# First layer's edge logits scattered into two dense tables in turn and joined by VectorE inside the attend

**Trace summary.** The page is one execution under the profiler, slowest core; times in us unless marked ns, Lnnn a source line. Parts: engine busy times, 40 slices in busy tenths (PEclk is TensorE's granted clock), DMA queues, the critical chain, the costliest instruction groups (busy, mean ns, idle before and its releaser), DMA issues.

```text
span 3610.8 us, 39491 instructions
## 1 busy us (share of the span) xinstructions
PE 2743.4 (76%) x12450; PEld 1962.5 (54%) x12450; DVE 2165.7 (60%) x5061; ACT 1348.4 (37%) x2276; POOL 727.5 (20%) x756
## 2 busy tenths in 40 slices
PE   6877777586866563548899998847885788887998
PEld 3422222273433221338799898843753454656998
DVE  7787777784444342548777877754855334666332
ACT  5854444360232221116555655531711110434110
POOL 1155555410476663110000000020000000000000
PEclk9999898897898786759999999978887789997999
DMA  9144444393455663036665665531000011000220
GB/s 284 60 130 129 133 130 127 108 310 120 124 166 151 134 142 88 1 121 245 229 212 174 230 226 200 202 127 71 1 14 12 31 40 66 1 14 28 105 79 21
DMA packets 96039, 432.14 MB, mean 120 GB/s; under 512 B 27119, under 2 KB 27375, under 8 KB 90495
## 3 DMA queue, kind: packets, MB, share of 16 engines
q1 hardware_dynamic: 50498, 266.56, 21.7%
q0 software_dynamic: 45296, 162.38, 16.1%
HBM read 376.84 MB, written 52.00 MB: 119 GB/s over the span
## 4 chain that ended last, share of the span: by engine, by line
PE 51%; DVE 12%; issue 12%; DMA 12%; POOL 8%; ACT 4%; SPq 0%; POOLq 0%; ACTq 0%; DVEq 0%
PE PS L827 10%; PE PS L1072 7%; PE PS L874 6%; DMA logits<-lgr,key 6%; PE PS L971 6%; PE PS L986 5%; POOL WB L646 4%; PE PS L973 2%; DMA WB<-src_rows,idx 2%; PE PS L860 2%; PE PS L989 2%; POOL logits L659 2%; PE PS L774 1%; PE PS L777 1%; DVE w2s L1967 1%
## 5 line engine op out<-in xcount | busy, mean ns | idle before, releaser
L795 PE MATMUL PS<-O,WB 125*128 x644 | 295.4, 600 | 154.9 <-ACT PS L1228 137.0
L827 PE MATMUL PS<-WB,XT 128*125 128x384 f32 (+1 forms) x1120 | 385.8, 507 | 33.7 <-DMA WB<-in_L_gnn_W 20.2
L971 PE MATMUL PS<-urowsT,w1s 128*128 128x384 f32 (+4 forms) x1164 | 360.2, 377 | 67.2 <-issue 55.4
L646 POOL DMA_INDIRECT WB<-src_rows,idx x322 | 313.9, 975 | 329.2 <-DVE idf L1567 126.7
L986 PE MATMUL PS<-hid,w2s 128*128 128x384 f32 (+3 forms) x1152 | 326.2, 356 | 0.5 <-DVE hid L1985 0.5
L827 PEld LDWEIGHTS PS<-WB,XT 128*125 128x125 f32 x1120 | 213.0, 191 | 199.2 <-issue 35.6
L874 PE MATMUL PS<-F,PT 125*125 125x96 f32 (+3 forms) x1500 | 293.7, 349 | 17.7 <-ACT PT L1262 8.2
L795 PEld LDWEIGHTS PS<-O,WB 125*128 125x128 f32 x644 | 134.9, 229 | 315.3 <-issue 283.2
L1687 DVE SCALAR_TENSOR_TENSOR WB<-PS,WB 128x776 f32<-128x776 f32 x161 | 155.7, 967 | 248.9 <-PE PS L795 248.2
L973 PE MATMUL PS<-urowsT,w1s 128*128 128x192 f32 (+4 forms) x1164 | 298.6, 257 | 0.0
L659 POOL DMA_INDIRECT logits<-lgr,key x242 | 240.9, 995 | 248.1 <-DMA logits<-lgr,key 136.9
(11 more groups left out here) (326 smaller groups left out, 4940.1 us busy)
## 6 DMA issues: line engine op xcount, KB each, us to landing
XN<-in_L_ffn_w SPq DMA_DIRECT2D x98, 769.0 KB, 4.2
PB<-in_L_ffn_w SPq DMA_DIRECT2D x97, 768.0 KB, 5.5
logits<-NEG SPq DMA_DIRECT2D x8, 1367.2 KB
WB<-logits SPq DMA_DIRECT2D x5, 2187.5 KB
WB<-targets SPq DMA_DIRECT2D x20, 512.0 KB, 4.9
slot_rows<-WB POOLq DMA_DIRECT2D x13, 768.0 KB, 30.0
slot_outs<-WB POOLq DMA_DIRECT2D x12, 768.0 KB, 55.0
C<-in_L_ffn_expert_w SPq DMA_DIRECT2D x8, 1152.0 KB, 5.3
```

What stands on the lines that cost most here:

```text
L646: pool.indirect_dma_start(out=gs[u], out_offset=None, in_=src_rows, in_offset=bass.IndirectOffsetOnAxis(ap=source[:, i:i + 1], axis=0)).th ...
L795: mm = pe.matmul(zw[i % 4][:, half, :], ohT[i % 2], O[0:R, bass.ds(c, 1), half * (GW // 2):(half + 1) * (GW // 2)] .rearrange("p o n -> p ...
L827: mm = pe.matmul(PS[0:R, 4 + g % 4, 0:hw], XT[:, k, t * R:(t + 1) * R], w[:, k, half * hw:(half + 1) * hw], start=(k == 0), stop=(k == kc ...
L971: pe.matmul(both(q % 2, columns), w1s[:, g % 2, 0, w:w + P], urowsT2[:, :, k * TU:k * TU + columns], start=k == 0, stop=False)
```

**Starting point.**

| | us |
|---|---|
| time, median of 3 runs | 3598.41 |
| lowest and highest | 3597.89, 3607.05 |
| profiled execution: its own time | 3612.64 |
| profiled execution: span | 3610.8 |
| VectorE busy | 2165.7 (60%) |
| TensorE busy | 2743.4 (76%) |
| GpSimd busy | 727.5 (20%) |
| share of the chain of waits in landings of the logits' scatters | 5.5% |

**Computes.**

```python
def gatv2(x, src, dst, Ws, bs, Wd, bd, attn):
    H, D = attn.shape
    fs = (x @ Ws + bs).reshape(-1, H, D)
    fd = (x @ Wd + bd).reshape(-1, H, D)
    e = jax.nn.leaky_relu(fs[src] + fd[dst], 0.2)
    logits = jnp.einsum('ehd,hd->eh', e, attn)
    m = jax.ops.segment_max(logits, dst, num_segments=N)
    ex = jnp.exp(logits - m[dst])
    denom = jax.ops.segment_sum(ex, dst, num_segments=N)
    alpha = ex / denom[dst]
    out = jax.ops.segment_sum(alpha[:, :, None] * fs[src], dst, num_segments=N)
    return jax.nn.elu(out)
```

**Modification.** The first convolution's logits of even tiles go to one table and those of odd tiles to a new one, so a scatter waits for the one two before it. Both are filled with -1e30 instead of zeros. The attend loads a tile of the first table whole and the other table's tile in pieces of 125 columns (CN, 0.5 MB each) through three buffers; VectorE joins each piece into the tile by a max: five joins ahead of the first unit, then one behind each of the first five units of a tile, for the next tile. The filling of the slot tables starts when sixteen units are masked instead of eight, the fourth linear's weights no longer wait for it, and the mask ends ahead of the blank rows' fill.

```diff
--- before.py
+++ after.py
@@ -37,7 +37,8 @@
 G2 = FC * D
 TU = 256
 NU = 8 + (2 * N - 8) // TU
-LOGITS0 = 16 * 2 * 10
+LOGITS0 = 16 * 2 * 18
+CN = 125
 SLOTS0 = 16 * (2 * NU + 1)
 SU = TU // P
 NP = (T - 1) * R + P
@@ -121,6 +122,8 @@
 
         src_rows = nc.dram_tensor("src_rows", [N, GW], F32, kind="Internal").ap()
         logits8 = nc.dram_tensor("logits8", [N * N + 1, 8], F32, kind="Internal").ap()
+        other8 = nc.dram_tensor("other8", [N * N + 1, 8], F32, kind="Internal").ap()
+        tables8 = [logits8, other8]
         logits1 = nc.dram_tensor("logits1", [N * N + 1, 1], F32, kind="Internal").ap()
         other1 = nc.dram_tensor("other1", [N * N + 1, 1], F32, kind="Internal").ap()
         tables1 = [logits1, other1]
@@ -249,6 +252,7 @@
         ltile = WB[0:R, 0:10000].rearrange("p (u n h) -> p u n h", u=2, h=8)
         ltile1 = WB[0:R, 0:2 * T * N].rearrange("p (k t n) -> p k t n", k=2, t=T)
         blank = WB[:, 10752:12288]
+        joint = [XTz[0:R, CN * 8 * b:CN * 8 * (b + 1)] for b in range(3)]
         wlin = [WB[:, 6144 * u:6144 * (u + 1)] for u in range(2)]
         TMP = W[:, :, :].rearrange("p a b -> p (a b)")[0:R, 0:1024]
         TMP2 = W[:, :, :].rearrange("p a b -> p (a b)")[0:R, 1024:2048]
@@ -338,7 +342,9 @@
         s_mul = sem("edge_products_ready")
         s_hd = sem("edge_head_sums_ready")
         s_lg = sem("edge_logits_ready")
-        s_sc = sem("edge_logits_scattered")
+        s_sc = [sem(f"head_logits_in_table{k}") for k in range(2)]
+        s_bt = [sem(f"other_logits{b}_loaded") for b in range(3)]
+        s_cmb = sem("logit_tables_joined")
         s_alt = [sem(f"edge_logits_in_table{k}") for k in range(2)]
         s_lt = [sem(f"logit_tile_loaded{u}") for u in range(2)]
         s_att = sem("attention_terms_ready")
@@ -462,13 +468,13 @@
                       .then_inc(s_par, 16)
 
             def fill_tables():
-                sp.wait_ge(s_zero, 1)
-                zeros = NEG[:, :, :].rearrange("p t n -> p (t n)")
-                flat8 = logits8[0:N * N].rearrange("n h -> (n h)").rearrange("(a p c) -> a p c", a=8, p=R)
-                for a, b in ((0, SPLIT), (SPLIT, R)):
-                    for k in range(8):
-                        sp.dma_start(flat8[k, a:b], zeros[a:b]).then_inc(s_zeroed, 16)
                 sp.wait_ge(s_low, 1)
+                low = C[:, :, :].rearrange("p t n -> p (t n)")
+                for table in tables8:
+                    flat8 = table[0:N * N].rearrange("n h -> (n h)").rearrange("(a p c) -> a p c", a=8, p=R)
+                    for a, b in ((0, SPLIT), (SPLIT, R)):
+                        for k in range(8):
+                            sp.dma_start(flat8[k, a:b], low[a:b]).then_inc(s_zeroed, 16)
                 for table in tables1:
                     flat1 = table[0:N * N].rearrange("(p b) h -> p (b h)", p=R)
                     for a, b in ((0, SPLIT), (SPLIT, R)):
@@ -515,7 +521,6 @@
                 else:
                     sp.wait_ge(s_out, units_before(g, ("table",)))
                     linear_weights(2)
-                    sp.wait_ge(s_zslots, SLOTS0)
                     linear_weights(3)
                 for t in range(T):
                     sp.wait_ge(s_frow, T * 2 * g + t + 1)
@@ -527,12 +532,21 @@
                     sp.wait_ge(s_idw, 32)
                 spread_targets(g)
                 if g == 0:
-                    sp.wait_ge(s_sc, 16 * ES)
+                    for k in range(2):
+                        sp.wait_ge(s_sc[k], 16 * ((ES + 1 - k) // 2))
+                    tiles = [x[0:N * N].rearrange("(t p n) h -> t p n h", t=T, p=R) for x in tables8]
                     for t in range(T):
                         if t >= 2:
                             sp.wait_ge(s_lm, 8 * (t - 1))
-                        tile = logits8[0:N * N].rearrange("(t p n) h -> t p n h", t=T, p=R)[t]
-                        in_two(lambda a, b: ltile[a:b, t % 2], lambda a, b: tile[a:b], s_lt[t % 2])
+                        in_two(lambda a, b: ltile[a:b, t % 2], lambda a, b: tiles[0][t, a:b], s_lt[t % 2])
+                        if t == 0:
+                            sp.wait_ge(s_blank, 1)
+                        for j in range(N // CN):
+                            q = N // CN * t + j
+                            wait(sp, s_cmb, q - 2)
+                            in_two(lambda a, b: joint[q % 3][a:b],
+                                   lambda a, b: tiles[1][t, a:b, CN * j:CN * (j + 1)].rearrange("p n h -> p (n h)"),
+                                   s_bt[q % 3])
                 else:
                     for k, table in enumerate(tables1):
                         sp.wait_ge(s_alt[k], 16 * ((ES + 1 - k) // 2))
@@ -651,8 +665,8 @@
 
                 pool.wait_ge(s_lg, ES * g + i + 1)
                 if g == 0:
-                    wait(pool, s_sc, 16 * i)
-                    table, done = logits8, s_sc
+                    wait(pool, s_sc[i % 2], 16 * (i // 2))
+                    table, done = tables8[i % 2], s_sc[i % 2]
                 else:
                     wait(pool, s_alt[i % 2], 16 * (i // 2))
                     table, done = tables1[i % 2], s_alt[i % 2]
@@ -673,13 +687,13 @@
                     if i >= LAG:
                         scatter(i - LAG, g)
 
+            pool.memset(C[:], NEGBIG).then_inc(s_low, 1)
             pool.memset(NEG[:], 0.0).then_inc(s_zero, 1)
-            pool.memset(C[:], NEGBIG).then_inc(s_low, 1)
             pool.wait_ge(s_mh, 1)
             rsqrt(0)
             edges(0)
             pool.wait_ge(s_blank, 1)
-            pool.wait_ge(s_lm, 8)
+            pool.wait_ge(s_lm, 16)
             for table, units in ((slot_rows, NU + 1), (slot_outs, NU)):
                 flat = table.rearrange("(a p b) d -> a p (b d)", a=units, p=P)
                 for a in range(units):
@@ -1649,7 +1663,7 @@
                 def finish(i):
                     u = i % EU
                     dve.wait_ge(s_hd, i + 1)
-                    wait(dve, s_sc, 16 * (i - 7))
+                    wait(dve, s_sc[i % 2], 16 * ((i - EU) // 2 + 1))
                     dve.scalar_tensor_tensor(out=lgr[:, u, :], in0=dots[:, u, :], scalar=0.8, in1=tails[i % 4],
                                              op0=ALU.mult, op1=ALU.add).then_inc(s_lg, 1)
 
@@ -1673,8 +1687,8 @@
                 finish(ES - 1)
                 counts_out()
                 mask_start()
+                mask_end(0)
                 dve.memset(blank, 0.0).then_inc(s_blank, 1)
-                mask_end(0)
 
             def second_edges():
 
@@ -1715,6 +1729,13 @@
                 units = T * h
                 place = unit_place(n)
 
+                def join(q):
+                    t, j = q // (N // CN), q % (N // CN)
+                    dve.wait_ge(s_lt[t % 2], 32 * (t // 2 + 1))
+                    dve.wait_ge(s_bt[q % 3], 32 * (q // 3 + 1))
+                    part = ltile[:, t % 2, CN * j:CN * (j + 1), :].rearrange("p n h -> p (n h)")
+                    dve.tensor_tensor(part, part, joint[q % 3], ALU.max).then_inc(s_cmb, 1)
+
                 def front(s):
 
                     head, t = place(s)
@@ -1727,7 +1748,10 @@
                     else:
                         wait(dve, s_tp, every + s - 3)
                         if n == 0:
-                            dve.wait_ge(s_lt[t % 2], 32 * (t // 2 + 1))
+                            if s == 0:
+                                for q in range(N // CN):
+                                    join(q)
+                            dve.wait_ge(s_cmb, N // CN * (t + 1))
                             src = ltile[:, t % 2, :, head]
                         else:
                             dve.wait_ge(s_lt[1], 32 * 4)
@@ -1736,6 +1760,8 @@
                     link(dve.tensor_tensor_reduce(out=w, in0=src, in1=NEG[0:R, t, :], scale=1.0, scalar=NEGBIG / 10,
                                                   op0=ALU.add, op1=ALU.max, accum_out=mx[:, r:r + 1]))
                     dve.tensor_scalar(nmx[:, r:r + 1], mx[:, r:r + 1], -1.0, None, ALU.mult).then_inc(s_lm, 1)
+                    if n == 0 and head < N // CN and t + 1 < T:
+                        join(N // CN * (t + 1) + head)
 
                 def back(s):
```

**After the run.** The kernel now needs 1.5% more time.

The changed kernel takes 3656.69 us (median of 8 runs, 3651.82 to 3665.78); the kernel before, beside it, 3604.44 us (8 runs). The ratio is 1.015, 95% interval 1.0134 to 1.0166: slower by 52 us. The profiled execution has a span of 3659.8 us, 49.0 us more than before.

The account below looks back on a forecast made before the run. The edge loop was taken as bound by the ring of VectorE, TensorE and ScalarE, the attend by VectorE. Terms -38 - 3 + 23 + 47 = +29 us, less overlap about +24, gave 3622 us, range 3598 to 3644.

Parts of the forecast that it names:

- The loop gains 38 us: First layer's edge loop: two tables lower the tile pitch from 3.28 towards 3.02 us, at best 42 us, 38 taken.
- The first unit gains 3 us: Between edge loop and attend: the first unit, at 728.54 us before, starts about 3 us earlier, behind mask work and five joins.
- Twenty joins inside the attend add 23 us: Attend, on VectorE: a join of 125x1000 costs 1.14 us, a third of the 3.42 us mask pass; twenty add 23.
- The stalls in front of the first joins add 47 us: Attend: tile loads come late for first joins; stalls of 5 us for tile 1 and 12, 15, 15 for tiles 2 to 4.
- Less some overlap: Whole sum: overlap of the terms takes the +29 us down to about +24 us.
- Nothing behind the attend: Layers after the attend: the prediction's sum has no term for them.
- The strongest rival forecast: Attend and loop: tile loads mostly hidden, stalls 15 us in all, loop gives its whole 42; about 3590 us; faster 0.19.

**Why the prediction was wrong.**

The forecast was 3622 us in a range of 3598 to 3644, slower by 24; the kernel takes 3656.69 and is slower by 52. The direction was right, and so was the mechanism (a shorter edge loop, paid for by joins and by waits for tile loads in the attend); the sum was too small. The step that failed is the term for those waits: 47 us put, 56.8 measured. To it come 5 us taken off for overlap without a row, and 10 us behind the attend that the sum did not have. A further 6 us lie in the starting point: the forecast added to 3598.41 us, and beside the changed kernel the kernel before takes 3604.44.

Main cause of the measured outcome: in the attend VectorE waits 55.2 us in all for the loads in front of the first joins of tiles 1 to 4, because a tile's load starts only when the tile before is used up and its first join comes one unit later (for tile 1, because its load stands in the queue behind the first tile's pieces); the joins' own work adds 22 us; against that stand 29 to 37 us gained in the edge loop.

With the joins three units later, and nothing else changed, the kernel took 3634.84 us and the stalls 30.7. With the two scattered tables and no join, which leaves out half of the edges, it took 3565.25 beside 3602.18 us, and its tile loads, again eight units ahead, cost 0.65 us between units. With the join and all logits scattered to one table it took 3706.4 us, with stalls of 55.9. With the slot tables' fills moved behind the attend the stalls were still 49.9. And the stalls are no matter of bandwidth alone: from 703 to 722 us, between two of them, the DMA engines were 33% busy.

- **The loop gains 38 us.** Right for the pair of traces: 36.8, by a pitch of 3.05 us ((662.9 - 174.8) / 160). The pitch of a stretch in which the wait in question did not bind (3.02 us) foretold the whole loop after. How slow the loop of before is was less sure: against the kernel that differs in the scatters alone the gain is 29.4.
- **The first unit gains 3 us.** Nearly: the stretch from the last head sum to it shrank by 1.7 us. Without the join it shrank by 12.2 (29.9 to 17.7), so the pieces, which could be loaded only after the mask, and five joins gave 10.5 us back.
- **Twenty joins inside the attend add 23 us.** Right: 22. A join took 1.20 us, not 1.14, and lengthened a unit by 1.11.
- **The stalls in front of the first joins add 47 us.** This is the mis-sized term: 55.2, and 1.6 on later pieces. I put 5, 12, 15 and 15 us for tiles 1 to 4 against the measured 10.1, 13.0, 15.0 and 17.1. More than half of the miss is tile 1, whose 5 us had no working: its load stands in the queue behind the first tile's pieces, which wait for joins, and was issued at 686.23 us, 4.9 us ahead of the first unit. For the others I took a weight load of 2304 KB (12.16 us) though the first join needs the tile and a piece, 2441 + 488 = 2930 KB. In proportion that is 15.5 us, less a unit of 1.9 makes 13.6; the stalls without the fills beside them, 13.1 to 13.6 us for tiles 2 to 4, agree. Four times 13.6 make 54, near the 55.2 in part by luck: it is too much for tile 1 and leaves out the fills' 5 us. A nearer row was there too, the landing of the tile's own load in the chain of before: 14.31 us for 2441 KB.

```profile
714.09 14.31 DMA WB<-logits
```

- **"Less some overlap", 5 us.** This had no row behind it, and no overlap came: the terms add up in the trace (1.1 - 36.8 - 1.7 + 79.4 = 42.0, and the second convolution's weights are loaded 42.05 us later).
- **Nothing behind the attend.** The sum had no term there, and the traces differ by 7.0 us more. The windows rows below, before and then after, start at the same step of the last graph layer and cover 50 us of an attend in code that the change leaves alone: the granted clock (after the busy times) is 0.83 in one and 0.73 in the other. The same steps are 41.0 us apart at its start (3101.27 and 3142.22) and 47.9 at its end (3179.78 and 3227.65).

```profile
3100.00:3150.00 50.00, 37.16 (x196) 31.76 (x195) 34.92 (x98) 30.91 (x56) 0.00 (x0) 0.83 0.00 1
```

```profile
3141.00:3191.00 50.00, 37.15 (x167) 32.39 (x166) 31.40 (x85) 27.25 (x49) 0.00 (x0) 0.73 0.00 0
```

From the load of the second convolution's weights to the end the eight traces took 2765.5 to 2782.5 us: those with one scattered table and no join 2769.1 to 2771.3, the changed kernel 2778.0, the one with the fills moved 2780.1, the one with the join alone 2782.5, the one with two tables and no join 2768.1 and the one with later joins 2765.5. The last has every table, fill and join of the changed kernel, so these 7 us are no fixed cost of the change. But one trace stands for each kernel, and the execution traced with later joins, 3625.85 us, was 9 below its median. The medians differ by 10 us more (52 less 42) than the pair of traces places ahead of the second convolution. Part of that is the trace compared with: the execution traced before took 3612.64 us, 8 above the median. In the kernel before with a spare table that is only filled (ratio 1.0009, interval 0.9996 to 1.0022), whose traced execution took 3606.68 us, the second convolution's weights were loaded at 833.62 us, 6 earlier; measured from there the changed kernel is 48.2 us later, and 4 of the 52 are left. The loop's gain, against that kernel's 519.7 us, is 32 us and not 37: a smaller gain, which the one trace at hand for the forecast could not show. The kernels with no join, with later joins and with the join alone have some 5, 8 and 12 us left by the same reckoning; what those are stays open. The order of mask and blank fill and the weights that no longer wait are in all of them and were not varied alone.

The strongest rival forecast, tile loads mostly hidden and the whole gain of the loop, was priced at 3590 us. It asked for stalls of 15 us in all. Three units more of lead took 24.5 us off the stalls, so by the same slope 15 us would have needed some six units of lead (an estimate); the code gave them one.

**What to carry to other kernels.**

When work is added in front of a consumer's first use of a buffer, count the lead anew: from the event that frees the buffer to the first instruction that now needs the data, against the load by its whole size, companions in the same queue included. Two buffers that were enough with eight units of lead are not with one, and the price comes once per refill. A serial wait can be priced from a stretch of the same loop in which it did not bind: here that stretch gave 3.02 us a tile and the changed loop took 3.05. But look at where the bill is paid before counting the gain.

**What the runs showed of the hardware.**

The granted clock of TensorE in the loop rose with the steadier work. Windows view (busy times of PE, PEld, DVE, ACT and POOL, each with its count, then granted clock, DMA share, GB/s), 200 to 650 us, of before (first trace) and, by hundreds, of after, 200 to 300 and 500 to 600 us; between them two steps of ten us of before:

```profile
200.00:650.00 450.00, 341.27 (x819) 126.94 (x817) 348.23 (x1021) 221.53 (x409) 263.85 (x270) 0.92 0.46 130
```

```profile
350.00:360.00 10.00, 5.10 (x13) 2.01 (x14) 5.74 (x18) 4.00 (x8) 4.88 (x6) 1.00 0.33 88
360.00:370.00 10.00, 8.72 (x18) 3.30 (x16) 6.97 (x21) 4.38 (x10) 6.67 (x7) 0.66 0.54 159
```

```profile
200.00:300.00 100.00, 77.46 (x196) 27.89 (x197) 84.31 (x247) 54.53 (x99) 64.30 (x66) 1.00 0.49 141
...
500.00:600.00 100.00, 77.24 (x196) 27.68 (x195) 83.84 (x246) 54.47 (x99) 63.93 (x66) 1.00 0.49 140
```

Before, with VectorE waiting up to 3.9 us for a product, TensorE stood at 2.4 GHz (a granted clock of 1.00) in 28 of the 45 steps of ten us and fell to 1.2 GHz in parts of the others, for a mean of 0.92: from 350 to 360 us it was busy for 5.10 us only, at 1.00, and the next ten have 0.66. After, it stayed at 2.4 GHz. The matmuls that VectorE waits for (groups of instructions of the loop, before and then after; count, busy us, mean ns):

```profile
L774 PE MATMUL PS<-O,WB 125*128 x321 | 160.1, 582 | 111.1 <-ACT PS L1211 107.1 <-DVE WB L1625 4.0
```

```profile
L788 PE MATMUL PS<-O,WB 125*128 x322 | 148.2, 542 | 86.9 <-ACT PS L1225 84.9 <-DVE WB L1639 1.9
```

They took 582 ns on average before and 542 after, so a part of the loop's gain may be a gain of clock; no run separates it. In the kernel that joins but scatters to one table the mean clock of the same 450 us was 0.96, the mean 564 ns and the loop 517.5 us. That the clock is higher where TensorE waits less agrees with the Trainium skill, "TensorE: Matmul & The Clock Gate", section "What's actually happening", by which activity releases the throttle.

A DMA share near 1 stands for different rates in the attend of after. With the engines 96% busy on a tile and pieces, 722 to 736 us, they moved 234 GB/s; with 98% busy on loads and fills, 811 to 833 us, 404 GB/s.

```profile
722.00:736.00 14.00, 2.42 (x20) 2.06 (x19) 1.01 (x4) 1.70 (x4) 0.00 (x0) 0.68 0.96 234
...
811.00:833.00 22.00, 17.20 (x110) 16.00 (x111) 20.47 (x56) 10.57 (x22) 0.00 (x0) 0.81 0.98 404
```

From the issue of tile 2's load to its first join passed 14.8 us (720.75 to 735.58) for 2930 KB, with two further pieces behind them in the queue. The Trainium skill, "DMA: Bandwidth & Descriptors", section "Anatomy of one DMA — SWDGE (gpsimd) path", fits a transfer as 2.0 us and its bytes at 436 GB/s; for 2930 KB that would be an estimate of 8.9 us. The fit is for transfers that GpSimd issues, these loads are issued by SP, and the measured 14.8 us decide.
